# First-layer causal mask: two products of 64 columns in place of two of 128

## The diff under test

For the first layer each of the two mask products now writes one half (64 columns) of the diagonal block, with its own 64x128 stationary table and a 64x64 moving table. Where half of the block's rows are wholly masked or wholly free for these columns, one row of the tables is spread over all of them. GpSimd builds a table of 64x640 with 11 further operations in the projection block; the mask scratch has 1024 columns in place of 9x128, stored by 3 transfers in place of 13, and the buffer of ones is half as long and stored by twice as many transfers. The second layer's products stay as they are.

```diff
+HP = P // 2
+EARLY_S, LATE_S, EARLY_T, LATE_T = 0, P, 2 * P, 3 * P
+ABOVE, BELOW = 4 * P, 4 * P + HP
+HALF_COLS = 4 * P + 2 * HP
...
-        ones = sb("one_rows", [2, CH])
+        half_masks = sb("half_masks", [P // 2, HALF_COLS], BF16)
+        ones = sb("one_rows", [2, CH // 2])
...
+            def place(to, width, base, step):
+
+                at = half_masks[:, to:to + width]
+                nc.gpsimd.affine_select(out=at, in_=at, compare_op=ALU.not_equal, fill=1.0, base=base,
+                                        pattern=[[step, width]], channel_multiplier=1).then_inc(masks_ready, 1)
+            place(LATE_S, HP, 1 - HP, 0)
+            place(LATE_S + HP, HP - 1, 0, -1)
+            place(EARLY_S, HP - 1, 0, -1)
+            place(EARLY_T + 1, HP - 1, -1, -1)
+            place(EARLY_T + HP, HP, 0, 0)
+            place(LATE_T + HP + 1, HP - 1, -1, -1)
...
-                rows = slice(P // 2 * h, P // 2 * (h + 1))
-                left, right = (ident_h[rows, a], mask_h[rows, a]) if lay.tiles == 2 else (ident_b, mask_b)
-                mm = nc.tensor.matmul(ps_s[:, bank_s + j, to:to + P], left, right, start=False, stop=a == lay.tiles - 1)
+                if lay.tiles == 2:
+                    rows, reach, to = slice(HP * h, HP * (h + 1)), (EARLY_S, LATE_S)[a], to + HP * a
+                    left, right, width = half_b[rows, reach:reach + P], half_b[rows, ABOVE:ABOVE + HP], HP
+                else:
+                    left, right, width = ident_b, mask_b, P
+                mm = nc.tensor.matmul(ps_s[:, bank_s + j, to:to + width], left, right, start=False, stop=a == lay.tiles - 1)
...
-                left, right = (ident_h[rows, a], future_h[rows, a]) if lay.tiles == 2 else (ident_b, future_b)
-                mm = nc.tensor.matmul(ps_t[:, n % BANKS, to:to + P], left, right, start=False, stop=a == lay.tiles - 1)
+                if lay.tiles == 2:
+                    rows, reach, to = slice(HP * h, HP * (h + 1)), (EARLY_T, LATE_T)[a], to + HP * a
+                    left, right, width = half_b[rows, reach:reach + P], half_b[rows, BELOW:BELOW + HP], HP
+                else:
+                    left, right, width = ident_b, future_b, P
+                mm = nc.tensor.matmul(ps_t[:, n % BANKS, to:to + width], left, right, start=False, stop=a == lay.tiles - 1)
```

More of the change, by code:

```diff
@@ L241, in masks_store @@
             def masks_store():
[L242 to L249, removed]
+                sp.wait_ge(masks_ready, 13)
+                sp.dma_start(masks_dram[:, 0:3 * P], masks[:].rearrange("p n c -> p (n c)")).then_inc(masks_stored, 16)
+                for h in range(2):
+                    sp.dma_start(masks_dram[HP * h:HP * (h + 1), 3 * P:], half_masks[:]).then_inc(masks_stored, 16)
             def ones_store():
@@ L253, in ones_store @@
                 for m in range(MAPS):
-                    for c in range(S // CH):
-                        sp.dma_start(ones_dram[:, m, c * CH:(c + 1) * CH], ones[:]).then_inc(ones_stored, 16)
+                    for c in range(2 * S // CH):
+                        sp.dma_start(ones_dram[:, m, c * CH // 2:(c + 1) * CH // 2], ones[:]).then_inc(ones_stored, 16)
             def residual_store(ch):
@@ L298, in _ @@
                         residual_store(ch + 1)
-            sp.wait_ge(masks_stored, 16 * 13)
-            sp.wait_ge(ones_stored, 16 * MAPS * S // CH)
+            sp.wait_ge(masks_stored, 16 * 3)
+            sp.wait_ge(ones_stored, 16 * MAPS * 2 * S // CH)
             sp.wait_ge(resid_stored, 16 * NCH)
@@ L664, in _ @@
             nc.gpsimd.tensor_copy(masks[:, 0], ident[:]).then_inc(masks_ready, 1)
-            pool.wait_ge(masks_zero, 2)
+            nc.gpsimd.memset(half_masks[:], 0.0).then_inc(masks_zero, 1)
+            pool.wait_ge(masks_zero, 3)
             nc.gpsimd.affine_select(out=masks[:, 1], in_=masks[:, 1], compare_op=ALU.is_ge, fill=NEG,
@@ L669, in _ @@
                                     base=0, pattern=[[1, P]], channel_multiplier=-1).then_inc(masks_ready, 1)
+            def place(to, width, base, step):
[8 more added lines that the diff above has]
+            place(LATE_T + HP + 1, HP - 1, -1, -1)
+            above, below = half_masks[:, ABOVE:ABOVE + HP], half_masks[:, BELOW:BELOW + HP]
+            nc.gpsimd.affine_select(out=above, in_=above, compare_op=ALU.is_ge, fill=NEG, base=0, pattern=[[-1, HP]],
+                                    channel_multiplier=1).then_inc(masks_ready, 1)
+            nc.gpsimd.affine_select(out=below, in_=below, compare_op=ALU.is_ge, fill=NEG, base=0, pattern=[[1, HP]],
+                                    channel_multiplier=-1).then_inc(masks_ready, 1)
+            pool.wait_ge(masks_ready, 11)
+            nc.gpsimd.affine_select(out=above, in_=above, compare_op=ALU.is_ge, fill=NEG, base=HP - 2, pattern=[[0, HP]],
+                                    channel_multiplier=-1).then_inc(masks_ready, 1)
+            nc.gpsimd.affine_select(out=below, in_=below, compare_op=ALU.is_ge, fill=NEG, base=-1, pattern=[[0, HP]],
+                                    channel_multiplier=1).then_inc(masks_ready, 1)
             nc.gpsimd.memset(ones[:], 1.0).then_inc(ones_set, 1)
@@ L824, in attention_block @@
         kst = sb("k_stack", [P, RING, MAPS, S], F32R)
-        masks = sb("masks", [P, 9, P], BF16)
-        ident_b, mask_b, future_b = masks[:, 0], masks[:, 1], masks[:, 2]
-        ident_h, mask_h, future_h = masks[:, 3:5], masks[:, 5:7], masks[:, 7:9]
+        masks = sb("masks", [P, 3 * P + HALF_COLS], BF16)
+        ident_b, mask_b, future_b = masks[:, 0:P], masks[:, P:2 * P], masks[:, 2 * P:3 * P]
+        half_b = masks[:, 3 * P:]
         vst = sb("v_stack", [P, 2, MAPS, QB, 32])
@@ L1811, in program @@
         ones_dram = nc.dram_tensor("one_rows_scratch", [2, MAPS, S], F32).ap()
-        masks_dram = nc.dram_tensor("masks_scratch", [P, 9, P], BF16).ap()
+        masks_dram = nc.dram_tensor("masks_scratch", [P, 3 * P + HALF_COLS], BF16).ap()
         with ExitStack() as values:
```

## The computation

```python
q1, k1 = (_apply_rope(q1, cos, sin), _apply_rope(k1, cos, sin))   # 32 heads of 16, 8 KV heads
q2, k2 = (_apply_rope(q2, cos, sin), _apply_rope(k2, cos, sin))
causal = jnp.where(jnp.tril(jnp.ones((S, S), dtype=bool)), 0.0, -1e+30)   # S = 1024, B = 2
s1 = jnp.einsum('bhqd,bhkd->bhqk', q1, k1) * scale + causal
s2 = jnp.einsum('bhqd,bhkd->bhqk', q2, k2) * scale + causal
a1, a2 = softmax(s1), softmax(s2)
attn = jnp.einsum('bhqk,bhkd->bhqd', a1 - lam_full * a2, v) * (1.0 - LAMBDA_INIT)
```

## Baseline

| what | value |
|---|---|
| median of 3 runs | 2274.96 us |
| profiled execution, its own time | 2278.46 us |
| span of its profile | 2275.9 us |
| PE matmul busy | 2146.3 us (94%), 16776 matmuls |
| PE weight load busy | 1432.9 us (63%) |
| VectorE busy | 1428.2 us (63%) |
| ScalarE busy | 1021.5 us (45%) |
| GpSimd busy | 242.3 us (11%) |

### One profiled run, no edit

How to read it: one execution, slowest core, us unless ns; L and a number is a source line. 1 busy time by engine, 2 the same in 40 slices (tenths; PEclk the granted TensorE clock), 3 DMA queues, 4 the chain that set the end, 5 groups by cost and what they waited for, 6 DMA issues and landing times. The chain is left out here.

```text
span 2275.9 us, 40884 instructions
## 1 busy us (share of the span) xinstructions
PE 2146.3 (94%) x16776; PEld 1432.9 (63%) x16776; DVE 1428.2 (63%) x1861; ACT 1021.5 (45%) x1853; POOL 242.3 (11%) x217
## 2 busy tenths in 40 slices
PE   6999969999999999999999999999796999999999
PEld 6888845555555555555555555555475888888887
DVE  6677646777777777777777766665154444443443
ACT  4433314666666666666666655556411011111100
POOL 3455410000000000000000000000000111111111
PEclk9999966999999999999999999999898999999999
DMA  5655491223333322333333454430451000000001
GB/s 213 231 199 189 183 183 19 41 43 49 49 49 48 47 40 41 45 46 49 49 49 63 100 103 93 91 64 12 155 234 38 29 28 28 28 0 28 28 1 74
DMA packets 96904, 173.88 MB, mean 76 GB/s; under 512 B 31720, under 2 KB 44648, under 8 KB 95752
## 3 DMA queue, kind: packets, MB, share of 16 engines
q1 hardware_dynamic: 96736, 171.50, 31.0%
HBM read 108.47 MB, written 61.15 MB: 75 GB/s over the span
## 5 line engine op out<-in xcount | busy, mean ns | idle before, releaser
L1151 ACT ACTIVATE att_probs<-att_scores_t 128x512 f32<-128x512 f32 x1440 | 786.8, 601 | 465.6 <-PE att_scores_t L1060 345.7
L997 PE MATMUL att_scores<-att_k_stack,att_q_stack 48*128 48x512 f32 (+5 forms) x1920 | 704.6, 420 | 49.0 <-DVE att_neg_tops L1192 19.8
L1047 PE MATMUL att_scores_t<-att_q_stack,att_k_stack 50*128 50x512 f32 (+5 forms) x1920 | 718.4, 423 | 11.1 <-ACT att_probs L1151 10.0
L1189 DVE TENSOR_REDUCE att_neg_tops<-att_scores 128x2 f32<-128x1024 f32 x480 | 564.7, 1220 | 104.4 <-PE att_scores L997 59.0
L1047 PEld LDWEIGHTS att_scores_t<-att_q_stack,att_k_stack 50*128 50x128 f32 (+1 forms) x1920 | 349.2, 188 | 254.6 <-ACT att_probs L1151 171.4
L997 PEld LDWEIGHTS att_scores<-att_k_stack,att_q_stack 48*128 48x128 f32 (+1 forms) x1920 | 354.2, 192 | 106.5 <-DVE att_neg_tops L1189 41.7
L1192 DVE TENSOR_REDUCE att_neg_tops<-att_scores 128x8 f32<-128x1024 f32 x240 | 293.9, 1225 | 194.6 <-PE att_scores L1010 188.7
L1098 PE MATMUL att_out<-att_probs,att_v_stack 128*32 128x512 f32 (+3 forms) x3840 | 385.5, 497 | 0.0
L1657 PE MATMUL ps_gate_up<-ht_all,win 128*128 128x512 f32 x1536 | 365.8, 391 | 15.9 <-DVE win L1733 15.9
L1010 PE MATMUL att_scores<-att_masks 64*128 64x128 bf16 (+1 forms) x2304 | 352.9, 226 | 0.0
L1060 PE MATMUL att_scores_t<-att_masks 64*128 64x128 bf16 (+1 forms) x2304 | 347.0, 225 | 0.0
(11 more groups left out here) (128 smaller groups left out, 1596.1 us busy)
## 6 DMA issues: line engine op xcount, KB each, us to landing
q_parts<-q_parts SPq DMA_DIRECT2D x48, 512.0 KB, 2.8
att_q_stack<-q_parts SPq DMA_DIRECT2D x192, 128.0 KB
k_parts<-q_parts SPq DMA_DIRECT2D x24, 512.0 KB, 3.8
att_k_stack<-k_parts SPq DMA_DIRECT2D x192, 64.0 KB
att_q_stack<-q_parts SPq DMA_DIRECT2D x24, 512.0 KB
att_k_stack<-k_parts SPq DMA_DIRECT2D x24, 512.0 KB
h_parts<-ht SPq DMA_DIRECT2D x16, 512.0 KB, 4.6
ht_all<-h_parts SPq DMA_DIRECT2D x2, 4096.0 KB, 25.1
```

What stands on the lines that cost most here:

```text
L997: mm = nc.tensor.matmul(ps_s[:, bank_s + j, to:to + width], q, k, start=True, stop=diagonal is None)
L1047: mm = nc.tensor.matmul(ps_t[:, n % BANKS, to:to + width], k, q, start=True, stop=diagonal is None)
L1151: nc.scalar.activation(probs[:, (NS * g + s) % PROBS, map_of(g, s, e)], ps_t[:, n % BANKS], ACT.Exp, scale=layer_of(g).scale).then_inc(exp ...
L1189: nc.vector.tensor_reduce(tops[:, par, maps, to], ps_s[:, bank:bank + 2], AX.X, ALU.max, negate=True).then_inc(freed, 1)
```

## A guess before measuring

TensorE was taken to bound the first layer's attention. From 2275 us, a 26 us gain on first mask products less about 2 us given back left 2251 us, with 2238 to 2268 us holding it 8 times in 10.

## On the chip

The edit saved 1.2% of the run time.

The changed kernel takes 2248.68 us (median of 4 runs, 2245.81 to 2254.0) against 2275.27 us for the kernel before on the same chip (2274.71 to 2276.1): a ratio of 0.9878, 95% interval 0.9866 to 0.989, or about 27 us less. The profiled execution itself took 2245.81 us, the fastest of the four, with a span of 2244.0 us against 2275.9. These two spans differ by 31.9 us, more than the medians do; where the extra seems to lie is told at the end.

What follows compares the result with a forecast made beforehand.

Steps and rivals of the forecast that it cites:

- TensorE sets the pace of the first layer's attention: In the first layer's attention TensorE was taken as the bound: PE busy 193.46 of 200 us, VectorE 156.90, ScalarE 136.92.
- 1024 rounds are on the path: First layer's 2048 mask products per side, both sides running at once: 1024 rounds of two products each, all counted.
- The distance from the first mask product to the second: About 0.065 us, read as streaming 128 columns; halving saves 0.025 us a round, 26 us over 1024 rounds.
- Halving the second product brings nothing: The second mask product of each round already hides under the next score's f32 weight load, so its gain is nothing.
- About 2 us are given back: Steps without a diagonal block, partly paced by ScalarE and VectorE, don't shrink and may give back about 2 us.
- The table's GpSimd work lies under the projection: The table's added GpSimd work and transfers were to hide under the projection, costing about nothing.

## Review

### Why the prediction was right, and where its terms were off

A round here is one block's pair of mask products, on both sides of the array at once; a group of four maps has 32. The main cause of the 27 us: the first of the two mask products streams 64 columns less in each round, and in most rounds nothing hides that stretch of TensorE's time. The distance from the first product's start to the second's fell from 0.07 to 0.04 us. With the first product alone put back to 128 columns the kernel took 2272.73 us against 2276.79 for the kernel before, and nearly the whole gain was gone; with the second alone put back it took 2256.66 us, and a group of work kept 0.69 of the 0.88 us it had gained. Timed on one group free of a longer transfer wait, the first product is worth 0.71 to 0.72 us and the second 0.15 to 0.16, whichever of the two is put back.

- TensorE sets the pace of the first layer's attention. Right for most of it: with PE busy 193 of 200 us before, a group of work fell from 30.34 to 29.46 us while the work of VectorE and ScalarE stayed the same. Six of a group's 32 rounds are an exception: four stand ahead of a wait for VectorE and two ahead of one for ScalarE, and what the first product gains in them is lost there.
- 1024 rounds are on the path, the two sides of the array running at once. That the sides run at once is borne out: 0.88 us a group over 32 groups is 28 us, where counting both sides' products one after the other would have doubled the prize. That all 1024 count is not: 26 of a group's 32 do, 832 in all.
- The distance from the first mask product to the second is streaming and not a floor of issue or of weight loads, so halving the columns brings 0.025 us a round. Right: the distance fell from 0.07 to 0.04 us, and 0.71 to 0.72 us a group over the 26 rounds that count are 0.027 us each. In all that is 23 us.
- Halving the second product brings nothing, because it streams under the next score's f32 weight load. Right in most rounds, wrong in some, and the term was mis-sized: 0 was forecast and 0.15 to 0.16 us a group measured, about 5 us in all. The weight load begins as the second product starts, and the score ended 0.50 us after that start before and 0.51 after (ends are modelled), about what a score takes when its load is in sight (0.49 to 0.50 us, against 0.39 to 0.40 when its load is hidden). With the second product at 192 columns the score still started 0.03 us after it, and the kernel took 2259.59 us, where 128 more columns in every round, in sight, would have come to some 2304. What the prediction left out is that the last round of a step has no score behind it: there the sums with the values follow, and their first load came 0.14 us after a second product of 128 columns and 0.12 us after one of 64. Four such rounds of a group pay; one more pays because transposes follow it, and one because ScalarE waits for its second product and a later score for ScalarE.
- About 2 us are given back in the steps that ScalarE and VectorE pace. It happened, and the term was too small. A step with four rounds became 0.08 us shorter and the step without a diagonal block behind it 0.10 us longer, where a score waits for VectorE; four rounds of 0.027 us in 32 groups are 3.5 us. ScalarE takes two rounds more, 1.7 us, and that in a step that does have diagonal blocks: its fourth score starts 0.94 us after the first round's second product whether the first products in between have 64 or 128 columns. This is read from the traces; no run took the waits away. So the first product brings 0.027 us in 1024 rounds, 28 us, less 5, and the second adds 5, which is an estimate from one group; forecast were 26, less 2, and nothing. That 2251 us was forecast and 2248.68 measured is in part luck, as the two mis-sized terms have opposite signs.
- The table's GpSimd work lies under the projection. Right: its operations end at 5.72 us (5.42 + 0.30), 2.6 us later than before, and GpSimd's next work, which waits for VectorE, begins at 11.43 us against 11.40 before. GpSimd's timeline in the changed kernel:

```profile
5.42 0.30 POOL L698 MEMSET one_rows<- 2x256 f32 x1
11.43 6.91 POOL L702 TENSOR_TENSOR xin<-xin,xn 128x512 f32<-128x512 f32 x4 [5.71 <-DVE xn L550]
```

The trace of the kernel before gives 0.10 us for the f32 weight load, the difference between a score with its load in sight (0.50 us) and one like the following, whose load began 0.23 us ahead of it:

```profile
1238.28 0.40 PE L1047 MATMUL att_scores_t<-att_q_stack,att_k_stack 50*128 50x512 f32 x1
```

The Trainium skill (TensorE: Matmul & The Clock Gate, section LDWEIGHTS) puts a load's time at its columns divided by 1.2, in ns, which is 107 ns for 128 columns; the trace agrees for these f32 loads. The bf16 loads of the mask tables, also of 128 columns, fit between two products that start only 0.04 us apart, so they are far shorter (their records, latency included, last 0.10 us against 0.19 for the f32 loads). The same page of the Trainium skill (section Weight-path perf modes) has a faster load for a full 128 columns of a type that isn't FP32; the trace agrees that there is a difference of this kind.

### What to carry to other kernels

Cutting columns pays only where nothing else fills the same stretch: look at what the engine does from one start to the next, and at which load runs beside it. Here a short product ahead of a 0.10 us f32 weight load was free up to the 192 columns that were tried, and the product ahead of a short bf16 load paid for every column. Look also at the last round of each step, where another kind of work follows and the hiding ends, and at waits for another engine: here what was gained just ahead of one was lost in it.

### What the hardware showed beyond that

The clock of the first attention group differs between executions. TensorE stands idle for 18 us there, waiting for the first loads, and works on at half the clock (0.50 granted, the 1.2 GHz level). The windows of the profiled executions have it return to full between 375 and 380 us before, between 370 and 375 after, and between 385 and 390 in the kernel with the second product put back. The changed kernel's windows (columns as above):

```profile
365.00:370.00 5.00, 5.00 (x58) 4.55 (x60) 2.77 (x3) 2.81 (x6) 0.00 (x0) 0.50 0.00 0
370.00:375.00 5.00, 5.00 (x46) 1.99 (x38) 3.21 (x3) 2.31 (x5) 0.00 (x0) 0.71 0.00 0
375.00:380.00 5.00, 5.00 (x66) 2.70 (x64) 4.27 (x5) 4.78 (x9) 0.00 (x0) 1.00 0.02 3
```

and those of the kernel with the second product put back:

```profile
380.00:385.00 5.00, 5.00 (x28) 1.71 (x28) 3.58 (x3) 3.26 (x6) 0.00 (x0) 0.50 0.00 0
385.00:390.00 5.00, 5.00 (x48) 2.47 (x44) 2.59 (x8) 1.83 (x4) 0.00 (x0) 0.71 0.00 0
390.00:395.00 5.00, 5.00 (x41) 2.21 (x37) 4.38 (x5) 3.46 (x8) 0.00 (x0) 1.00 0.05 12
```

GpSimd's idle time ahead of the third copy of values, which ends with this stretch, was 91.43 us before, 86.87 us after and 93.87 us in that kernel. This goes with the 4 us by which the two profiled spans differ beyond the 28 us of the groups, and it is likely a part of the spread of 8 us among the changed kernel's runs; that it sets that spread was not shown.
